# Block 0's routing spread over pairs 46 to 62, blocks written out, and a block's sum copied ahead of a gate

**Profiler page.** One profiled execution on the slowest core, in us unless ns is written; L12 is line 12 of the kernel. 1 busy time (PEld: TensorE's weight loads), 2 busy tenths in 40 slices (PEclk: granted clock), 3 DMA queues, 4 the chain that ended last, 5 costly groups with the idle time before them and its releaser, 6 DMA issues. The chain is left out here.

```text
span 1326.5 us, 35334 instructions
## 1 busy us (share of the span) xinstructions
PE 1239.5 (93%) x12473; PEld 685.7 (52%) x12473; DVE 1090.9 (82%) x1898; ACT 886.2 (67%) x1588; POOL 997.1 (75%) x1193
## 2 busy tenths in 40 slices
PE   3899999999999999999997789999999999989998
PEld 0466666666666666666554444444444443434443
DVE  6688888888888888888988668787877788787875
ACT  4588877777777777777775465655656665657554
POOL 1788888888888888888886566767676776767665
PEclk9999999999999999999998989999999999999999
DMA  6345565565665556565532343435343434444342
GB/s 179 90 102 110 105 111 109 103 116 114 116 108 109 109 104 118 112 117 104 117 83 45 71 142 115 142 102 157 111 128 121 143 113 127 129 123 135 109 156 89
DMA packets 186843, 152.36 MB, mean 115 GB/s; under 512 B 104720, under 2 KB 143952, under 8 KB 186704
## 3 DMA queue, kind: packets, MB, share of 16 engines
q1 hardware_dynamic: 186704, 150.50, 47.0%
HBM read 80.16 MB, written 3.15 MB: 63 GB/s over the span
## 5 line engine op out<-in xcount | busy, mean ns | idle before, releaser
L1098 PE MATMUL bank<-arena 128*128 128x65 f16 (+5 forms) x12344 | 1228.5, 264 | 72.4 <-DVE arena L1068 19.4
L1098 PEld LDWEIGHTS bank<-arena 128*128 128x128 f16 (+3 forms) x12344 | 670.3, 98 | 619.2 <-issue 108.0
L520 POOL TENSOR_TENSOR arena<-arena 128x512 f16<-128x512 f32 x512 | 546.0, 1093 | 107.2 <-ACT arena L674 106.8
L556 POOL TENSOR_TENSOR arena<-arena 128x256 f16<-128x256 f32 x528 | 345.4, 682 | 161.2 <-ACT arena L735 156.3
L674 ACT ACTIVATE arena<-bank 128x512 f32<-128x512 f32 x512 | 291.5, 594 | 125.9 <-PE bank L1098 109.9
L986 DVE TENSOR_REDUCE arena<-bank 128x2 f32<-128x1024 f32 x256 | 311.8, 1219 | 49.7 <-PE bank L1098 49.6
L735 ACT ACTIVATE arena<-arena 128x512 f16<-128x512 f32 x264 | 164.4, 623 | 166.6 <-DVE arena L1068 165.6
L1068 DVE TENSOR_TENSOR arena<-arena,bank 128x512 f32<-128x512 f32 x264 | 181.7, 688 | 59.7 <-ACT bank L730 36.8
L1060 DVE TENSOR_TENSOR arena<-arena,bank 128x512 f32<-128x512 f32 x256 | 174.8, 683 | 50.1 <-PE bank L1098 21.2
L730 ACT ACTIVATE bank<-bank 128x512 f32<-128x512 f32 x264 | 153.2, 580 | 44.2 <-PE bank L1098 43.5
L995 DVE SCALAR_TENSOR_TENSOR arena<-bank,arena 128x512 f16<-128x512 f32 x128 | 95.5, 746 | 25.7 <-ACT arena L664 25.7
(11 more groups left out here) (101 smaller groups left out, 385.6 us busy)
## 6 DMA issues: line engine op xcount, KB each, us to landing
arena<-coef_rows SPq DMA_DIRECT2D x512, 128.0 KB, 2.9
arena<-arena SPq DMA_DIRECT2D x256, 128.0 KB, 2.4
arena<-arena SPq DMA_DIRECT2D x64, 256.0 KB, 3.1
arena<-in_L_attn_x SPq DMA_DIRECT2D x9, 256.0 KB, 4.1
arena<-in_L_ffn_Wg SPq DMA_DIRECT2D x32, 64.0 KB, 2.3
arena<-in_L_ffn_Wu SPq DMA_DIRECT2D x32, 64.0 KB, 2.2
arena<-in_L_ffn_Wd SPq DMA_DIRECT2D x32, 64.0 KB, 2.1
arena<-arena SPq DMA_TRANSPOSE x128, 3.5
```

The costliest lines, as they stand in the source:

```text
L520: last = pool.tensor_tensor(num_lo[:, u % 2, s, h, :], num[:, u % 2, s, h, :], num_hi[:, u % 2, s, h, :, 1], ALU.subtract)
L556: last = pool.tensor_tensor(hid_lo[:, r, at], hid[:, r, at], hid_hi[:, r, at], ALU.subtract)
L1098: return nc.tensor.matmul(out_, lhsT, rhs, start=start, stop=stop, skip_group_check=True)
```

**Starting point.**

| | us |
|---|---|
| median of 3 runs | 1325.71 (1323.05 to 1326.19) |
| profiled execution | 1328.22 |
| its span | 1326.5 |
| TensorE busy | 1239.5 (93%) |
| VectorE busy | 1090.9 (82%) |
| GpSimd busy | 997.1 (75%) |
| ScalarE busy | 886.2 (67%) |

**Reference program.**

```python
def _route(x, router_w, e_bias):
    scores = jax.nn.sigmoid(x @ router_w.T)
    sfc = scores + e_bias[None, :]
    group_scores = jax.lax.top_k(sfc.reshape(T, G, E // G), 2)[0].sum(-1)
    _, gidx = jax.lax.top_k(group_scores, TOPK_GROUP)          # 4 of 8 groups
    gmask = jax.nn.one_hot(gidx, G, dtype=sfc.dtype).sum(1)
    masked = jnp.where(jnp.repeat(gmask, E // G, axis=1) > 0, sfc, 0.0)
    _, topk_idx = jax.lax.top_k(masked, K)                     # 8 of 64 experts
    w = jnp.take_along_axis(scores, topk_idx, axis=1)
    return topk_idx, w / (w.sum(-1, keepdims=True) + 1e-20) * SCALE

h = silu(einsum('th,ehi->tei', x, Wg)) * einsum('th,ehi->tei', x, Wu) * coef[:, :, None]
out = einsum('tei,eih->th', h, Wd) + silu(x @ SWg) * (x @ SWu) @ SWd

x = x + attention(layernorm(x))       # the attention ends in a layer norm of its own
x = x + experts(layernorm(x))
```

**Modification.** Block 0's routing starts at pair 46 instead of 56, and its tables name a pair and a slot for each piece; scores of block 0 come from an exponential on ScalarE with an addition and a reciprocal on VectorE, where they came from a sigmoid. Choosing 4 of 8 groups is done with the eight largest and a replacement, on each 128 tokens, where all groups were compared in pairs. The working tiles of block 0 move to other places, the coefficient rows are sent to HBM in the last pair, gate and up of the first tile are issued in the last pair, and the pieces of the drain stand at other tiles. A second transposing transfer is issued behind tile 8's coefficients, where it stood behind tile 4's. The loops over blocks are written out, as are pairs 44 to 51 on three engines. ScalarE copies the sum of a finished block ahead of the SiLU of tile 3 of the next one, where it stood behind the split of tile 2.

```diff
-FIRST, LOOP_END = 12, 52
-ROUTE_0 = 56
-
-
-DVE_0 = {0: (1,), 1: (2,), 2: (3,), 9: (7,), 10: (8,), 15: (12,), 21: (16,), 22: (17,), 23: (18, 19), 24: (20, 21),
-         25: (22, 23), 26: (24,), 27: (25,), 28: (26,), 29: (27,), 30: (28,)}
-POOL_0 = {0: (1,), 2: (2,), 3: (3,), 7: (6,), 10: (8,), 20: (14,)}
-ACT_0 = {5: (4,), 6: (5,), 12: (9,), 13: (10,), 15: (11,), 19: (14,), 31: (30,)}
-PE_0 = {15: (8,), 19: (11,), 31: (27,)}
-
-
-DVE_N = {1: (1,), 2: (2,), 3: (3,), 8: (7,), 9: (8,), 15: (12,), 19: (16,), 20: (17,), 21: (18, 19), 22: (20, 21),
-         23: (22, 23), 24: (24,), 25: (25,), 26: (26,), 27: (27,), 28: (28,)}
-POOL_N = {3: (3,), 5: (2,), 6: (6,), 9: (8,), 17: (14,)}
-ACT_N = {5: (4,), 6: (5,), 11: (9,), 12: (10,), 14: (11,), 17: (14,), 30: (30,)}
-PE_N = {11: (8,), 14: (11,), 27: (27,)}
-
-
-PE_TAIL_UP = {2: ((64, 0),), 3: ((64, 1),), 4: ((64, 2), (64, 3))}
+FIRST, LOOP_END = 12, 44
+ROUTE_0 = 46
+LOGITS_AT = 57
+
+
+DVE_0 = {(46, 3): (1,), (47, 3): (2,), (48, 3): (3,), (52, 3): (7,), (53, 3): (8,), (56, 1): (12,), (57, 3): (15,),
+         (58, 3): (16,), (59, 2): (17,), (59, 3): (18, 19), (60, 2): (20,), (60, 3): (21,), (61, 0): (23, 24),
+         (61, 1): (25,), (61, 2): (26,), (61, 3): (27, 28)}
+POOL_0 = {(47, 3): (2,), (49, 0): (3,), (50, 3): (5,), (51, 3): (6,), (54, 0): (8,), (58, 0): (14,)}
+ACT_0 = {(50, 0): (4,), (50, 1): (5,), (55, 0): (9,), (55, 1): (10,), (56, 1): (11,), (57, 1): (14,), (62, 1): (30,)}
+PE_0 = {(56, 0): (8,), (57, 0): (11,), (62, 1): (27,)}
+
+
+DVE_N = {1: (1,), 2: (2,), 3: (3,), 9: (7,), 10: (8,), 15: (12,), 19: (16,), 20: (17,), 21: (18, 19), 22: (20,),
+         23: (21,), 24: (23, 24), 25: (25,), 26: (26,), 27: (27, 28)}
+POOL_N = {3: (3,), 4: (2,), 6: (5,), 7: (6,), 10: (8,), 17: (14,)}
+ACT_N = {5: (4,), 6: (5,), 12: (9,), 13: (10,), 15: (11,), 18: (14,), 32: (30,)}
+PE_N = {11: (8,), 13: (11,), 27: (27,)}
+
+
+PE_TAIL_UP = {2: ((64, 0), (64, 1)), 3: ((64, 2), (64, 3))}
 PE_TAIL = {3: ((65, 3),), 6: ((66, 3),)}
-ACT_TAIL = {2: ((64, 2),), 4: ((65, 2),)}
-DVE_TAIL = {2: ((64, 1), (64, 2)), 3: ((64, 3),), 4: ((65, 0), (65, 2)), 6: ((66, 0),), 9: ((67, 0),)}
+ACT_TAIL = {4: ((65, 2),)}
+DVE_TAIL = {1: ((64, 1), (64, 2)), 2: ((64, 3),), 4: ((65, 0), (65, 2)), 8: ((66, 0),), 11: ((67, 0),)}
...
-        xin, x2 = [tiles4(take(S))], [tiles4(take(S))]
+        xin = [tiles4(take(S))]
         ya = tiles4(take(S))
-        bn, mean_var = tiles4(take(QT * 6)), tiles4(take(QT * 2))
-        veps, rstd, total, share, nmean, shift = (take(QT) for _ in range(6))
-        tri = take(G * G)
+        x2 = [tiles4(take(S))]
...
-        scores = tiles4(take(QT * E))
+        scores_n = take(QT * E)
         assert top[0] <= xT_lo_at + dead
         top[0] = wqkv_at
-        work1, work2, work3, work4 = (take(QT * E) for _ in range(4))
-        sfc = tiles4(take(QT * E))
+        work_n = [take(QT * E) for _ in range(4)]
+        sfc_n = take(QT * E)
...
-        ps_gate = [ps8[0], ps8[1], ps8[4]]
-        ps_up = [ps8[2], ps8[6], ps8[5]]
+        ps_gate = [ps8[4], ps8[0], ps8[1]]
+        ps_up = [ps8[5], ps8[2], ps8[6]]
...
         def bank_c(m):
 
-            return ps_proj if isinstance(m, int) and m == 0 else ps_turn
+            return ps_turn
+
+        def halves(ap):
+            rows = ap.rearrange("p t d -> p (t d)")
+            return [rows[:, i * QT * E:(i + 1) * QT * E] for i in range(2)]
+
+        work_0 = halves(xn[:, 0:QT, :]) + halves(ya)
+
+        def work(m):
+            return work_0 if m == 0 else work_n
+
+        def sfc(m):
+            return tiles4(halves(xf)[0] if m == 0 else sfc_n)
+
+        def scores(m):
+            return tiles4(halves(xin[0])[0] if m == 0 else scores_n)
...
         def blocks(eng, run):
 
-            run(0, 0, False)
-            with eng.Fori(0, B // 2 - 1) as i:
-                run(i * 2 + 1, 1, False)
-                run(i * 2 + 2, 0, False)
-            run(B - 1, 1, True)
+            for n in range(B):
+                run(n, n % 2, n == B - 1)
...
+                if p == PAIRS - 1:
+                    sp.wait_ge(coef_sb, 1)
+                    sp.dma_start(coef_hbm[0], coef_rows[0]).then_inc(coef_out, 16)
                 t = p + 3
+                if p == ROUTE_0 - 1:
+                    sp.wait_ge(scores_t, 8 * (p - 1))
+                    load_x(0, 0)
                 if valid(t):
                     wait(sp, scores_t, 8 * p)
...
-                    if isinstance(p, int) and p == ROUTE_0:
-                        load_x(0, 0)
...
-                sp.wait_ge(coef_sb, n + 1)
-                sp.dma_start(coef_hbm[r], coef_rows[r]).then_inc(coef_out, 16)
-                if not later:
+                if later:
+                    sp.wait_ge(coef_sb, n + 1)
+                    sp.dma_start(coef_hbm[r], coef_rows[r]).then_inc(coef_out, 16)
+                else:
                     sp.wait_ge(scores_t, 8 * (PAIRS - 2))
                 sp.wait_ge(coef_out, n * 16 + 16)
...
                     if k == 4 and not later:
+                        load_x(1, 1)
                         turn(PAIRS, PAIRS % HP)
-                        load_x(1, 1)
+                    if k == 8 and not later:
                         turn(PAIRS + 1, (PAIRS + 1) % HP)
...
-                if k == 1 and isinstance(m, int) and m == 0:
-
-                    pool.wait_ge(scores_t, 8 * ROUTE_0)
-                    pool.memset(tri, 1.0).then_inc(tri_done, 1)
-                    pool.wait_ge(tri_done, 1)
-                    pool.affine_select(out=tri.rearrange("p (g h) -> p g h", g=G), in_=tri.rearrange("p (g h) -> p g h", g=G),
-                                       compare_op=ALU.is_gt, fill=0.0, base=0, pattern=[[1, G], [-1, G]],
-                                       channel_multiplier=0).then_inc(tri_done, 1)
...
-                if k == 6:
+                if k == 5:
 
                     pool.wait_ge(scaled, m + 1)
                     pool.tensor_tensor(ya, ya, gamma_b.unsqueeze(1).broadcast_to([P, QT, D]), ALU.mult).then_inc(gained, 1)
+                if k == 6:
...
                     act.wait_ge(logits, m + 1)
-                    nc.scalar.activation(scores, bank_c(m)[:, 0:QT * E].rearrange("p (t e) -> p t e", t=QT), ACT.Sigmoid).then_inc(sigm, 1)
+                    rows = bank_c(m)[:, 0:QT * E].rearrange("p (t e) -> p t e", t=QT)
+                    if m == 0:
+                        nc.scalar.activation(scores(m), rows, ACT.Exp, scale=-1.0).then_inc(logit_exp, 1)
+                    else:
+                        nc.scalar.activation(scores(m), rows, ACT.Sigmoid).then_inc(sigm, 1)
...
+                    if k == 3 and n > 0:
+                        take_sum(n - 1)
                     silu(n * TILES + k, (r * TILES + k) % 6)
                     hid_hi_tile(n * TILES + (k - 1), (r * TILES + k - 1) % 6)
                     if isinstance(n, int) and n == 0:
                         tail(run, ACT_TAIL.get(k, ()))
-                    if k == 3 and (not isinstance(n, int) or n > 0):
-                        take_sum(n - 1)
...
+            tail(run, ((PAIRS, 2),))
...
+                work1, work2, work3, work4 = work(m)
+                if k == 15:
+                    dve.wait_ge(logit_exp, 1)
+                    nc.vector.tensor_scalar(scores(m), scores(m), 1.0, None, ALU.add).then_inc(logit_sum, 1)
+                    dve.wait_ge(logit_sum, 1)
+                    nc.vector.reciprocal(scores(m), scores(m)).then_inc(sigm, 1)
...
                 if k == 19:
                     settled()
                     then(nc.vector.tensor_tensor(sec1, mid1, lo1, ALU.max))
-                    own(nc.vector.tensor_tensor(gsum, hi1, sec1, ALU.add))
-
-                mine = gsum.rearrange("p (t g) -> p t g", t=QT).unsqueeze(3).broadcast_to([P, QT, G, G])
-                other = gsum.rearrange("p (t g) -> p t g", t=QT).unsqueeze(2).broadcast_to([P, QT, G, G])
-                pairs3, pairs4 = (w.rearrange("p (t g h) -> p t g h", t=QT, g=G) for w in (work3, work4))
+                    then(nc.vector.tensor_tensor(gsum, hi1, sec1, ALU.add))
+
                 taken, masked = (w.rearrange("p (t e) -> p t e", t=QT) for w in (work3, work4))
+                groups, left = (w.rearrange("p (t g) -> p t g", t=QT) for w in (gsum, rank))
+                first = work2[:, 0:QT * G].rearrange("p (t g) -> p t g", t=QT)
                 if k == 20:
+                    for t in range(QT):
+                        own(nc.vector.max(first[:, t, :], groups[:, t, :]))
                     settled()
-                    own(nc.vector.tensor_tensor(pairs4, other, mine, ALU.is_gt))
-                    own(nc.vector.tensor_tensor(pairs3, other, mine, ALU.is_ge))
+                    own(nc.vector.memset(first[:, :, TOPG:], 3.0e38))
+                    settled()
                 if k == 21:
+                    for t in range(QT):
+                        own(nc.vector.match_replace(left[:, t, :], first[:, t, :], groups[:, t, :], -3.0e38))
```

(104 more changed lines are left out.)

**After the run.** The kernel now needs 1.4% less time.

| | us |
|---|---|
| before, median of 4 runs | 1325.95 (1323.05 to 1326.24) |
| after, median of 4 runs | 1306.66 (1305.86 to 1307.23) |
| ratio after to before | 0.9856, 95% interval 0.984 to 0.9873 |
| profiled execution of after, and its span | 1306.13, 1304.3 |
| TensorE busy, span, after | 1233.4 (95%) |

A forecast was written before the change was run, and what follows sets the result against it. The prediction took TensorE to bound the kernel nearly everywhere. From 1325.7 us it subtracted 14 us at the handover and 9 us in the later blocks, giving about 1303 us, with a range from 1289 to 1318 us.

The forecast's parts named there:

- 14 us at the handover: From attention to expert blocks, 640 to 785 us: about 12 of 31 us lost remain, less 5 us charged, 14 gained.
- 9 us in the blocks: Seven later blocks: about 8 us from the earlier sum copy, perhaps 1 us from the shorter choice of groups.
- the moved transfer: Handover: moving the transfer wait ahead of the coefficient loads, one of three edits behind the gain, without its own size.
- 8 us for the copy and nothing for the loops: Later blocks: copying a block's sum one gate earlier takes about 8 of 10.5 us; writing loops out gains nothing.
- The 28.9 us of idle time: TensorE's idle time in seven later blocks, 13.5 us of it at line 1068 and 10.5 us at the sum's copy.
- The coefficients are there before the drain.: Handover: block 0's routing over 17 pairs instead of 8 readies coefficients before the drain; part of 14 us net.
- The first gate product inside the last pair: Handover: starting this product inside the last attention pair was one of three edits behind the gain, without its own size.
- I charge 5 us: Attention pairs with little slack, densest near 59 to 61: some 20 us of added VectorE routing costs 5 us.
- The worst case of the prediction: Pairs 46 to 61: routing costs nearly its full 20 us, drain stays idle, ending near 1335 us; chance of slower 0.07.
- The shorter choice of groups perhaps 1 us: Later blocks: choosing groups with less work takes perhaps 1 of the 13.5 us TensorE idles at line 1068.

**Why the prediction was right in its time and wrong in its reasons.**

**The main cause.** The kernel became 19.3 us faster (1325.95 to 1306.66 us, ratio 0.9856 with 0.984 to 0.9873) through two small parts of the change. With nothing but the loops over blocks written out, and one transposing transfer of the drain issued behind tile 8's coefficients instead of tile 4's, the kernel before took 1309.79 us against 1326.68 (0.9873, 0.9857 to 0.9889). Call this the two-edit kernel. All the rest of the change, the early routing, the new tables, the shorter choice of groups, the moved copy and the other drain edits, is left with 0.17% together, which the intervals don't tell from nothing.

**The sum.** 14 us at the handover and 9 us in the blocks, 1303 us, were predicted. The traces showed 14.3 and 8.2 us and the times 19.3 in all. Both terms met their size, and for the most part by luck: of the causes named for them only the moved transfer did its part, and it had no price of its own. In the blocks, 8 us for the copy and nothing for the loops were wrong in opposite directions and made up for each other. The 28.9 us of idle time that the prediction gave to seven later blocks also hold the end of block 0, since the stretch starts at 785 us and the sum of block 0 comes at 833.44.

**"The block's sum copied one gate earlier should take about 8 of the 10.5 us; writing the loops out, nothing."** This step failed, and it is the largest error. ScalarE's copy of a finished block's sum moved alone, in the kernel before, gave 1323.39 us against 1323.68 (0.9992, 0.9979 to 1.0005): TensorE no longer waited for the copy, but waited 4.8 us more for GpSimd's split and 2.2 us more for VectorE a few tiles on. Writing out the loops alone, which was put at nothing without a reason, gave 1316.51 us against 1326.3 (0.9937, 0.9916 to 0.9958), and with the copy in its old place its wait fell from 10.5 to 2.5 us. So the wait named the copy, and more than the copy's place set its length. The loop is not all of it either: with only the copy put back in the changed kernel, whose loops are written out, TensorE waited for it seven times, 12.4 us in all. Which of the other edits brings these waits back, no run shows.

**What a loop costs here.** Three things show in the traces. In the looped blocks the stretch that carries most of the next block's routing, from one pair of landmark transposes to the next, takes 34.97 to 34.99 us, in block 0 ahead of the loop 34.30 (785.04 to 819.34 us); with the loops alone written out, the six blocks take 34.28 to 34.64 us. The intervals between two sums that hold a loop's turn are about 1.3 us longer than the rest (71.98 and 71.92 against 70.57 to 70.70 us, copy moved alone). And ahead of the hidden product, VectorE waits 18 times on its own preceding product, 3.5 us in all, where the written-out kernel has one such wait of 0.4 us. What in a loop makes it slower (the values held in registers, the branches, the fetching of instructions), no run here separates. The Trainium skill, "Advanced Engine Details and Errata", section "Control Flow Timing", gives about 51 ns for a branch and about 108 ns for a compare and branch; no run here measures a branch by itself, and the 1.3 us by which the intervals with a turn are longer is more than ten times that.

**"The coefficients are there before the drain."** This was held to bring the handover's gain, and failed. With the second half of block 0's routing put back to pairs 61 to 63 the changed kernel took 1303.63 us (0.9852), no worse than the change itself. In the kernel before, the coefficients were in HBM when those of tiles 1 to 4 were read, from 743.43 us on; those of tile 5 were asked for at 761.04 us, because they stood in SyncE's queue behind two transposing transfers for which SyncE waited 6.0 us on the drain. With the second of them alone moved the kernel before took 1318.89 us against 1326.3 (0.995, 0.9933 to 0.9967), and VectorE's wait fell from 6.16 to 1.32 us. The prediction named this wait and the moved transfer, but gave neither a price of its own. The first gate product inside the last pair, named too, shows no gain: with the whole former drain order the changed kernel took 1312.86 us (0.9915, 0.9898 to 0.9932), with the transfer alone put back 1317.49 us (0.9942, 0.9919 to 0.9964). The Trainium skill, "Perfetto Trace Analysis", section "DMA Optimizations", suggests giving inputs and outputs to different DMA-issuing engines, above all with loops or control flow; the case here is another one, a load held up behind a transfer within on-chip memory, and no run tried a second engine.

**"I charge 5 us" for routing in crowded pairs.** The cost was smaller as far as the traces show it: the last maxima of the attention part began 1.3 us later (718.2 us against 716.9), and TensorE idled 1.5 us in the 160 us before 640 us, where it had not idled. The worst case of the prediction (some 20 us) did not come.

**"The shorter choice of groups perhaps 1 us" and the new tables.** They have no gain that the runs show in the blocks. The six blocks behind block 0 took 69.7 us each with the loops alone written out and 70.2 us in the whole change. In the whole change the coefficients are copied at tile 32 instead of 30, and VectorE waits 27.1 us for their rows from 785 to 1300 us, where the two-edit kernel waits 12.7; no run changes that tile alone. In that setting the early copy of the sum does pay: with it alone put back, the six blocks took 70.5 us each, and the way from block 0's routing to the last transposition 497.0 us against 493.4. By the times the kernel went from 1306.66 to 1312.33 us, each measured in a comparison of its own, but 3.1 us of its trace's loss arose ahead of the first copy.

**What stays open.** The changed kernel reaches the end of block 0 some 7 us sooner than the two-edit kernel (819.11 against 826.34 us) and then loses 3.2 us in six blocks. The first half of the early routing, the choice of groups in the drain and a higher granted clock (1.00 against 0.83 from 700 to 740 us) may share these 7 us, and no run parts them. That the loops must be written out in the changed kernel as well was not tried.

**What to carry to other kernels.**

The instruction that a wait names need not be what the wait is worth: 10.5 us of waits named the copy, and moving it alone gave at most 0.2%. Compare looped iterations with the same code written out, and run the edit alone, before such a wait gets a price. A transfer that waits for its data holds up all that is issued behind it in the same queue, so read the issuing engine's own timeline where a consumer waits for data that was ready. When a change has many parts, run the two or three that the traces point at without the others; the parts that were meant to do the work may be worth nothing.

**What the runs showed of the hardware.**

Written-out code was faster than the same code in a loop though TensorE's own program of matmuls stayed the same (12,344 of them in both): 0.63% of the time with nothing else changed. With the transfer moved in both, it is 1.7 us a block (69.7 us against 71.4). The profile counts 35,334 instructions with the loops and 34,014 with nothing but the loops over blocks written out.

The granted clock of the handover is not the same from one trace to another: identical code from 640 to 740 us got 0.97 and 1.00 in the changed kernel and 0.94 and 0.96 in the one with the copy of the sum put back, and was 3.1 us later behind it. Each kernel has one trace, so whether the execution or the kernel makes the difference stays open. A difference of 3 us between two such traces says little without the times.
